# Cross-attention and routed experts: loads regrouped, and values, sums, ranks and marks of batch 0 placed earlier

## The diff under test

The host packs the loads differently: x in the order of its tile in memory, the query and key weights with the plain context in `w_first`, the value weights with the doubled context in `w_second`, both forms of the output weights in `w_out`, and the two row biases in `const`. Eleven loads ahead of the slots' blanking become eight, two of them on ScalarE's queue. The key bias is added on VectorE while it masks, without ScalarE's copy. The orders on TensorE, VectorE and ScalarE change as the diff shows.

```diff
@@ loads, sync
-            sp.dma_start(x_sb[:, 0:CB // 2, :], xv[:, 0:CB // 2, :]).then_inc(x_in[0], 16)
-            sp.dma_start(wq[:], w_query).then_inc(wq_in, 16)
-            sp.dma_start(w1st[:], w_first).then_inc(first_in, 16)
-            sp.dma_start(w2nd[:], w_second).then_inc(second_in, 16)
-            sp.dma_start(x_sb[:, CB:C, :], xv[:, CB:C, :]).then_inc(x_in[1], 16)
+            sp.dma_start(x_sb[:, 0:CB, :], x[:, 0:CB, :]).then_inc(x_in[0], 16)
+            sp.dma_start(xT[:, 0:S], x_cols[:, 0:S]).then_inc(xT_in[0], 16)
+            sp.dma_start(x_sb[:, CB:C, :], x[:, CB:C, :]).then_inc(x_in[1], 16)
+            sp.dma_start(cst[:], const).then_inc(cst_in, 16)
             sp.dma_start(xT[:, S:NTOK], x_cols[:, S:NTOK]).then_inc(xT_in[1], 16)
-            sp.dma_start(brow[:], rows_1.to_broadcast([P, D + E])).then_inc(brow_in, 16)
-            sp.dma_start(cst[:], const).then_inc(cst_in, 16)
-            sp.dma_start(wo_r[:, E:E + D], w_out).then_inc(wo_in, 16)
+            sp.dma_start(w3rd[:], w_out).then_inc(third_in, 16)
@@ mask_keys, vector (both batches now before the queries are scaled)
-                v.tensor_tensor(kblk[...], k_sb[...], w1st[:, KMASK:KMASK + HG]..., ALU.mult).then_inc(kblk_ok, 1)
+                v.scalar_tensor_tensor(kblk[...], k_ps[...], w1st[:, KB:KB + 1],
+                                       w1st[:, KMASK:KMASK + HG]..., ALU.add, ALU.mult).then_inc(kblk_ok, 1)
@@ vector, after the queries of batch 0
+            dve.wait_ge(cst_in, 16)
+            for b in range(B):
+                dve.wait_ge(v_ok, b + 1)
+                add_value_bias(b)
+            mask_values(0)
+            dve.wait_ge(wor_ok, 1)
+            v.tensor_copy(wo_r[:, 0:E], wor_ps).then_inc(wor_copied, 1)
             dve.wait_ge(x_in[1], 16)
             need(stats_first(range(CB, C)))
             need(moments_first(range(CB, C)))
             variance_first(range(CB, C))
-            dve.wait_ge(brow_in, 16)
-            (add_value_bias, mask_values(0) and the copy of wor_ps stood here)
@@ vector, slots of batch 0 and statistics of batch 1
             store_slots(0, s8)
+            need(float_slots(0))
+            for n in range(CB - 2):
+                mark_slots(n)
             for n in range(CB, C, 2):
                 ...
-            slots0_ok = float_slots(0)
             need(in_slots(0))
             ...
-            for n in range(CB - 2):
+            for n in range(CB - 2, CB):
                 mark_slots(n)
             choose(1)
             ...
-            mark_slots(CB - 2)
             dve.wait_ge(rank_ok, 2)
             ...
-            mark_slots(CB - 1)
-            low_part(0)
-            low_part(1)
             need(slots1_ok)
-            for n in range(CB, C):
-                mark_slots(n)
+            for i in range(2):
+                mark_slots(CB + 2 * i)
+                low_part(i)
+                mark_slots(CB + 2 * i + 1)
@@ scalar
-            act.dma_start(x_sb[:, CB // 2:CB, :], xv[:, CB // 2:CB, :]).then_inc(x_in_act, 16)
-            act.dma_start(xT[:, 0:S], x_cols[:, 0:S]).then_inc(xT_in[0], 16)
+            act.dma_start(w1st[:], w_first).then_inc(first_in, 16)
+            act.dma_start(w2nd[:], w_second).then_inc(second_in, 16)
-            a.activation(k_sb..., k_ps, ACT.Identity, bias=w1st[:, KB:KB + 1]).then_inc(k_sb_ok, 1)
-            for n in range(len(units)):
+            for n in range(len(units) - 1):
                 sigmoid(n)
             router_sigmoids(0)
+            sigmoid(len(units) - 1)
+            act.wait_ge(shift2_ok, 1)
+            normalise_x1(range(0, 2))
             ...
-            act.wait_ge(shift2_ok, 1)
-            normalise_x1(range(0, CB))
+            normalise_x1(range(2, CB))
@@ tensor
-            keep_warm(att[:], 6)
+            keep_warm(misc[:], 6)
             pe.wait_ge(cen_ok, 1)
-            pe.wait_ge(wq_in, 16)
-            mm(cen_ps, cen[:], wq[:], start=True, stop=True).then_inc(wqc_ps_ok, 1)
             pe.wait_ge(first_in, 16)
-            mm(k_ps, w1st[:, KW:KW + D], ctx2[:, :, 0:SK], start=True, stop=True).then_inc(k_ok, 1)
+            mm(cen_ps, cen[:], w1st[:, QW:QW + D + E], start=True, stop=True).then_inc(wqc_ps_ok, 1)
+            mm(k_ps, w1st[:, KW:KW + D], w1st[:, CTX:CTX + B * SK], start=True, stop=True).then_inc(k_ok, 1)
+            keep_warm(misc[:], 1)
             pe.wait_ge(wqc_ok, 1)
             project_q(0)
             project_q(1)
+            pe.wait_ge(second_in, 16)
+            values(0, 0)
             ...
             spread_scale(range(0, 2), scale_ps[0])
-            pe.wait_ge(second_in, 16)
-            values(0, 0)
+            values(0, 1)
             ...
             spread_scale(range(2, CB), scale_ps[1])
-            values(0, 1)
             values(0, 2)
-            values(1, 0)
+            for t in range(KT):
+                values(1, t)
             scores(0)
-            values(1, 1)
-            values(1, 2)
-            pe.wait_ge(q_scaled, 1)
-            mm(wor_ps, w2nd[:, ON:ON + D], irw[:, 0:E], start=True, stop=True).then_inc(wor_ok, 1)
-            pe.wait_ge(q_sb_ok, 2)
+            pe.wait_ge(third_in, 16)
+            mm(wor_ps, w3rd[:, ON:ON + D], irw[:, 0:E], start=True, stop=True).then_inc(wor_ok, 1)
             project_q(2)
             scores(1)
             attend(0, 0)
             scores(2)
+            attend(0, 1)
             ...
             spread_scale(range(CB, C), scale1_ps[:])
-            attend(0, 1)
+            attend(0, 2)
             scores(3)
-            attend(0, 2)
             residual(0)
             residual(1)
+            for n in range(2):
+                project_out(n)
+            for n in range(2, CB):
+                residual(n)
+            for n in range(2, CB):
+                project_out(n)
             scores(4)
-            project_out(0)
-            project_out(1)
-            residual(2)
-            residual(3)
-            project_out(2)
-            project_out(3)
             attend(1, 0)
             scores(5)
```

More of the change, by code:

```diff
@@ L49 @@
 LEAD = 3
-KW, KB, QB, OB = 0, D, D + 1, D + 2
+QW, KW = 0, D + E
+KB, QB, OB = KW + D, KW + D + 1, KW + D + 2
 KMASK = OB + 1
 CTX = KMASK + HG
[L55 to L59, removed]
+NFIRST = CTX + B * SK
+VW, CTX2, CTXN = 0, D, 2 * SK + 1
+NSECOND = D + B * CTXN
+ON, OT = 0, D
+NOUT = 2 * D + E
 RAW = E
@@ L69 @@
 TILE_NO = BASE + E
-NCONST = TILE_NO + NX
+BV = TILE_NO + NX
+SB = BV + D
+NCONST = SB + E
 TILES_PER = (1 - 2.0 ** -12) / P
@@ L83, in key_mask, with constants @@
     return t
-def constants():
+def constants(value_bias, router_bias):
     t = np.zeros((P, NCONST), np.float32)
@@ L99, in constants, with build_program @@
     t[:, TILE_NO:TILE_NO + NX] = P * np.arange(NX)
+    t[:, BV:BV + D] = value_bias
+    t[:, SB:SB + E] = router_bias
     return t
-def build_program(nc, x, x_cols, w_query, w_first, w_second, w_out, rows_1, const, weights, b2, out):
+def build_program(nc, x, x_cols, w_first, w_second, w_out, const, weights, b2, out):
     F32, F32R, BF16, I32 = mybir.dt.float32, mybir.dt.float32r, mybir.dt.bfloat16, mybir.dt.int32
@@ L119, in build_program @@
         w2nd = sb("w2nd", [P, NSECOND])
-        wq = sb("wq", [P, D + E])
         wqi = sb("wqi", [P, D + E + P])
-        wo_r = sb("wo_r", [P, E + D])
+        w3rd = sb("w3rd", [P, NOUT])
         cen = sb("cen", [P, P])
         cst = sb("cst", [P, NCONST])
-        brow = sb("brow", [P, D + E])
         tri_bf = sb("tri_bf", [P, 2 * P], BF16)
@@ L135, in build_program @@
         xn = sb("xn", [P, C, D])
-        k_sb = sb("k_sb", [P, B, SK])
         q_sb = sb("q_sb", [P, NTOK])
@@ L194, in build_program @@
         half_s = S // 2
-        k_ps, cen_ps = allp[:, 0, 0:B * SK], allp[:, 1, 0:D + E]
+        k_ps, cen_ps = att[:, 0:B * SK], allp[:, 5, 0:D + E]
         q0_ps = [allp[:, 2, 0:half_s], allp[:, 3, 0:half_s]]
         v_ps = allp[:, 4:6, :]
-        scale_ps = [att[:, 0:half_s], misc[:, 0:half_s]]
+        scale_ps = [allp[:, 0, 0:half_s], allp[:, 1, 0:half_s]]
         wor_ps = att[:, 0:E]
@@ L212, in build_program @@
         x1 = rows[:, :, RAW:RAW + D]
+        wo_r = w3rd[:, OT:OT + E + D]
         slots_dram = nc.dram_tensor("slots_dram", (NT * P, ROW), F32).ap()
-        x_in, x_in_act, xT_in = [sem(f"x_in{b}") for b in range(B)], sem("x_in_act"), [sem(f"xT_in{b}") for b in range(B)]
-        wq_in, first_in, second_in, wo_in, cst_in, brow_in = (sem("wq_in"), sem("first_in"), sem("second_in"), sem("wo_in"),
-                                                              sem("cst_in"), sem("brow_in"))
+        x_in, xT_in = [sem(f"x_in{b}") for b in range(B)], [sem(f"xT_in{b}") for b in range(B)]
+        first_in, second_in, third_in, cst_in = sem("first_in"), sem("second_in"), sem("third_in"), sem("cst_in")
         w_in, b2_in = sem("w_in"), sem("b2_in")
@@ L232, in build_program @@
```

(66 more changed lines are left out.)

## The computation

```python
q, k, v = proj(layernorm(x), Wq, bq), proj(ctx, Wk, bk), proj(ctx, Wv, bv)   # x (2,512,128), ctx (2,77,128)
attn = sigmoid(einsum('bhqd,bhkd->bhqk', q, k) / sqrt(8))                     # 16 heads of 8
x = x + einsum('bsd,ed->bse', merge(attn @ v), Wo) + bo
t = layernorm(x).reshape(1024, 128)
p = softmax(t @ switch_w + switch_b)                                         # 8 experts
e = argmax(p)
x = x + max(p) * (gelu(t @ w1[e] + b1[e]) @ w2[e] + b2[e])                   # w1 (8,128,512), w2 (8,512,128)
```

## Where the time went without the edit

| what | value |
|---|---|
| median of 3 runs | 83.29 us |
| profiled execution, own time | 82.96 us |
| its span in the profile | 81.1 us |
| PE busy | 65.0 us (80%) |
| PE weight load busy | 46.2 us (57%) |
| DVE busy | 41.6 us (51%) |
| ACT busy | 41.7 us (51%) |
| POOL busy | 31.7 us (39%) |
| chain that ended last, by engine | PE 57%, DMA 11%, DVE 8%, issue 8%, ACT 5%, POOL 4% |

### One profiled run, no edit

How to read it: one execution, slowest core, us unless ns; L and a number is a source line. 1 busy time by engine, 2 the same in 40 slices (tenths; PEclk the granted TensorE clock), 3 DMA queues, 4 the chain that set the end, 5 groups by cost and what they waited for, 6 DMA issues and landing times.

```text
span 81.1 us, 1522 instructions
## 1 busy us (share of the span) xinstructions
PE 65.0 (80%) x467; PEld 46.2 (57%) x467; DVE 41.6 (51%) x185; ACT 41.7 (51%) x109; POOL 31.7 (39%) x46
## 2 busy tenths in 40 slices
PE   3949979997994987519949899699999999999000
PEld 1238935152353243413415599599999999999000
DVE  0342299605129548898499602565855555453100
ACT  0613279584666092585950387616666665555000
POOL 6360007200002400278728840007786755444620
PEclk9999999999999999995699999999999999999965
DMA  0999999999970000000211111999999967111100
GB/s 7 259 340 334 280 184 333 422 410 416 414 289 4 0 0 0 0 0 33 71 33 33 41 67 38 251 314 305 269 235 354 366 232 274 63 40 32 59 1 0
DMA packets 10121, 13.79 MB, mean 170 GB/s; under 512 B 1017, under 2 KB 7548, under 8 KB 10112
## 3 DMA queue, kind: packets, MB, share of 16 engines
q1 hardware_dynamic: 8960, 12.22, 47.5%
q0 software_dynamic: 736, 1.07, 4.1%
q10 hardware_dynamic: 416, 0.39, 1.6%
HBM read 11.60 MB, written 2.54 MB: 174 GB/s over the span
## 4 chain that ended last, share of the span: by engine, by line
PE 57%; DMA 11%; DVE 8%; issue 8%; ACT 5%; POOL 4%; SPq 1%; POOLq 0%; DVEq 0%
PE allp L1013 12%; PE allp L849 8%; PE att L1024 7%; PE allp L1024 7%; PE att L864 5%; DMA w1st<-w_first 5%; PE misc L977 4%; DMA shared<-slots_dram 3%; POOL slots_dram L328 3%; DMA slots_dram<-rows,slot 3%; ACT shared L756 3%; PE allp L817 2%; ACT xn L767 2%; PE misc L822 2%; PE allp L879 1%
## 5 line engine op out<-in xcount | busy, mean ns | idle before, releaser
L805 ACT ACTIVATE shared<-allp,w_sb 128x128 f32<-128x128 f32 x60 | 17.0, 370 | 11.3 <-PE allp L1013 11.3
L334 POOL DMA_INDIRECT result<-shared x15 | 14.6, 976 | 15.1 <-DVE shared L699 7.2
L1013 PE MATMUL allp<-shared,w_sb 128*128 128x128 f32 x120 | 15.8, 276 | 0.4 <-ACT shared L797 0.4
L756 ACT ACTIVATE shared<-allp 103x1024 f32<-103x1024 f32 x12 | 11.6, 1020 | 7.0 <-PE allp L849 7.0
L1013 PEld LDWEIGHTS allp<-shared,w_sb 128*128 128x128 f32 x120 | 14.5, 192 | 0.8 <-ACT shared L797 0.8
L328 POOL DMA_INDIRECT slots_dram<-rows,slot x8 | 8.6, 1072 | 3.6 <-issue 2.1
L319 POOL TENSOR_TENSOR rows<-var_eps,half 128x2 f32<-128x2 f32 x4 | 2.8, 697 | 18.1 <-DVE var_eps L457 18.1
L977 PE MATMUL misc<-one_hot,xn 128*128 128x512 f32 x8 | 5.7, 828 | 3.8 <-ACT xn L767 2.6
L1024 PE MATMUL att<-w_sb,shared 128*128 128x128 f32 x64 | 8.5, 275 | 0.0
L1024 PEld LDWEIGHTS att<-w_sb,shared 128*128 128x128 f32 x64 | 7.8, 192 | 0.0
L849 PE MATMUL allp<-q_sb,kblk 32*103 32x512 f32 x48 | 6.7, 628 | 0.9 <-issue 0.4
(11 more groups left out here) (160 smaller groups left out, 94.1 us busy)
## 6 DMA issues: line engine op xcount, KB each, us to landing
w_sb<-weights SPq DMA_DIRECT2D x4, 1028.0 KB, 10.6
w_sb<-weights SPq DMA_DIRECT2D x7, 514.0 KB, 6.1
slots_dram<-blank SPq DMA_DIRECT2D x1, 990.0 KB, 8.5
shared<-slots_dram SPq DMA_DIRECT2D x1, 528.0 KB, 5.5
b_sb<-b SPq DMA_DIRECT2D x1, 512.0 KB, 13.8
b_sb<-b SPq DMA_DIRECT2D x7, 64.0 KB, 7.3
shared<-slots_dram SPq DMA_DIRECT2D x1, 264.0 KB, 3.0
xT<-tokens_T ACTq DMA_DIRECT2D x1, 256.0 KB, 4.0
```

The costliest lines, as they stand in the source:

```text
L334: gp.indirect_dma_start(out, bass.IndirectOffsetOnAxis(ap=srow[:, i, TOK:TOK + 1].bitcast(I32), axis=0), o_sb[:, i, :], None, bounds_check ...
L756: a.activation(probs[:, b, t, 2 * pr:2 * pr + 2, :], pair[n % NP][0:KR, :, :], ACT.Sigmoid, scale=float(DH) ** -0.5).then_inc(prob_ok, 1)
L805: a.activation(hT[:, i % 3, k * P:(k + 1) * P], h_ps[i % 2][:, k * P:(k + 1) * P], ACT.Gelu_apprx_tanh, bias=w_sb[:, i, WB + k:WB + k + 1] ...
L1013: ins = mm(h_ps[i % 2][:, k * P:(k + 1) * P], w_sb[:, i, W1 + k * P:W1 + (k + 1) * P], sxnT[:, i, :], start=True, stop=True)
```

## A guess before measuring

The prediction took the kernel as bound by a chain through the start, attention with batch 0's routing, and batch 1's routing, with the experts behind. Sum: 83.3 - 2.0 + 0.7 - 1.3 = 80.7 us, between 79.2 and 82.3.

## Timing with the edit

Run time went down by 3.6%.

The changed kernel took 80.17 us (median of 4 executions, 79.77 to 81.1) against 83.14 us before (4 executions, 82.32 to 83.4). The ratio is 0.964, with a 95% interval from 0.953 to 0.975: faster. Run again later beside the experiments (6 and 11 executions), it took 80.78 us against 82.99; the ratio is 0.975 (0.963 to 0.988), whose interval reaches across 2%. Both ratios leave out executions more than 1.5% above the fastest of the same kernel. Over all executions of this study the medians are 80.6 us (10 of the changed kernel) and 83.2 us (22 of the kernel before), 2.6 us apart. Single executions of one kernel differ by some 2 to 3 us, which is why the traces have to carry the explanation.

The account below looks back on a forecast made before the run.

Parts of the forecast that it names:

- 2.0 in attention: Attention: with batch 0's projection ahead of the fifth scores, batch 1's first products on the probabilities start at about 24.2, not 26.25.
- 0.7 for marks in the way: Attention: marking two tiles, 0.86 us, now stands before batch 1's statistics and gives back some 0.7 us.
- 1.3 at the ranks: Routing of batch 1: ranks came 1.4 us late behind batch 0's direct products; running those before gains 1.3 us.
- The weights land about 1.2 us sooner: Start: the transfer carrying the first key product's weights, issued first on its own queue, lands about 1.2 us sooner.
- The first scores gain 0.4 us only: Start: centring, one warming and two more value products stand in front, so first scores gain only about 0.4 us.
- The reload and all behind it keep their length: After routing: the reload of the slots at 49.23 and all behind it move along with unchanged length.
- The strongest way in which it could have been slower: Start: larger transfers land no sooner and TensorE stays at half clock through first scores; about 84.3 us; slower by over 2%: 0.07.
- its 1.0 and 1.1 us: Start, slower case: 1.0 us for the products put in front and 1.1 us for the scores at half clock.

## Looking back

### Why the prediction was right

The prediction was 80.7 us, from 83.3 less 2.0 in attention, plus 0.7 for marks in the way, less 1.3 at the ranks. The kernel took 80.17 us, and the medians over all executions are 2.6 us apart, which is the sum of the three terms. That they agree to a tenth is partly luck, since what the first scores gained depended on the execution.

The main cause of the outcome is that GpSimd's scatter of batch 1, with the reload and the experts behind it, comes 2.3 us sooner after the first scores (29.10 us behind them against 31.38), of which 1.65 to 2.24 us reach the last products of the chain. Three things bring it: batch 0's output projection stands ahead of the fifth scores, the value products are done ahead of the first scores, and batch 1's ranks no longer wait behind direct products at half rate. How soon the first scores themselves come is the second part, and there the change and TensorE's rate at the start are mixed. The ten traces, one execution each (us; the query products are the first long group on TensorE; the last three columns are counted from the first scores; the last is the start of the chain's last products):

| kernel | own time | query products | first scores at | batch 1's first products with the values | batch 1's first scatter | last products |
|---|---|---|---|---|---|---|
| before | 82.96 | 1.91 | 11.18 | 15.07 | 31.38 | 62.11 |
| before, nine warming products for six | 83.44 | 1.91 | 11.91 | 15.07 | 31.02 | 61.85 |
| changed, first trace | 79.78 | 1.13 | 9.57 | 13.36 | 29.10 | 60.46 |
| changed, second trace | 80.59 | 2.04 | 10.79 | 13.35 | 29.09 | 60.14 |
| changed, weights issued third | 82.26 | 1.91 | 12.60 | 13.35 | 29.09 | 59.98 |
| changed, TensorE busy ahead of the ranks | 80.84 | 2.05 | 11.31 | 13.35 | 29.09 | 59.87 |
| changed, old order around the projection | 80.61 | 1.10 | 9.77 | 14.61 | 30.34 | 61.16 |
| changed, marks put back late | 79.99 | 1.10 | 9.88 | 13.36 | 28.68 | 60.02 |
| changed, marks late, TensorE busy | 80.68 | 2.05 | 11.70 | 13.35 | 28.69 | 59.32 |
| changed, old order and marks late | 80.04 | 1.10 | 9.92 | 14.60 | 29.81 | 60.44 |

Batch 1's first products with the values come 1.7 us sooner after the first scores in every trace with the new order, whatever the rate at the start. With only that order put back they waited 1.05 us for VectorE again and came 1.25 us later; the other 0.47 us are there with the loads, the start and the values alone. This part of the cause is shown by traces; in time the run with the old order (80.99 us) is not set off from the changed kernel.

The first scores are less certain. With the weights issued third in place of first, everything else as changed, the kernel took 82.27 us against 80.78, and the last products of its chain came 1.65 us later than in the second trace of the changed kernel. But that order of loads puts the first scores 1.42 us behind those of the kernel before, so the 1.65 us are not a net gain. In the seven traces with the weights issued first they began at 9.57 to 9.92 us where the query products ran at full rate and at 10.79, 11.31 and 11.70 where they did not, against 11.18 before.

Step by step:

- *The weights land about 1.2 us sooner.* Right in the main: the first product that needs them began at 4.6 to 4.8 us in six of the seven traces that have this order of loads, against 5.93 before, but at 5.22 in the changed kernel's first trace, a gain of 0.7 us.
- *The first scores gain 0.4 us only.* Not settled. It was 0.4 us in the second trace of the changed kernel and 1.6 us in the first, where the query products took 1.13 us against 1.91; in the two traces in which the half rate lasted longest the first scores came 0.1 and 0.5 us later than before. What the prediction's sum lacked was this state of TensorE's clock as a term of its own: with the same instructions it is worth up to 2.1 us.
- *Batch 1's products with the values at 24.2, a gain of 2.0 us.* They began at 22.93 in the first trace and at 24.14 in the second. The second has 2.11 us of gain, 1.72 us of it behind the first scores.
- *Two marks ahead of batch 1's statistics give back 0.7 us.* Right: from the first scores to the first statistics of batch 1 it is 20.75 us with them and 20.14 without, 0.6 us.
- *The ranks gain 1.3 us, since the direct products no longer stand in front of them.* This is the step that holds only in part. It was 1.3 us against the kernel before, whose direct products ran at half rate (3.28 us at a granted clock of 0.59): batch 1's slots came late and the scatter waited 1.52 us, of which 1.2 us are gone now. Little more could be won there, since GpSimd works on batch 0's scatter until 38.33 while the slots are ready at 37.81. In the execution traced with the marks put back late, the products ran at full rate and took 1.98 us; the ranks still stood behind them, the scatter had 0.41 us of idle time, and the span was 77.7 us against 77.8. With the marks late and TensorE kept busy ahead of those products the kernel took 80.79 us, like the changed kernel's 80.78. So the early marks and ranks protect against a half clock; a gain beyond that is not shown.
- *The reload and all behind it keep their length.* Off by 0.4 to 0.5 us: from the issue of the reload to the last products of the chain it was 24.06 us before, and 24.52 and 24.48 in the two traces of the changed kernel. The direct products had moved less (TensorE began the first expert 2.92 us earlier, the reload was issued 3.72 us earlier), and with the wait at tile 4, the first that comes by the reload, down from 0.8 to 0.2 us TensorE caught up with the last part of the reload at tile 7.

The strongest way in which it could have been slower was larger transfers that land no sooner while TensorE stays at half clock. The half rate did come in some executions, and in two traces it put the first scores at 11.31 and 11.70 us, later than before; but the weights landed sooner in all seven traces with the weights issued first, and these two executions still took 80.84 and 80.68 us. The 84.3 us that the prediction gives for this case cannot be worked out again from it: 83.3 with its 1.0 and 1.1 us is 85.4, and the gain set against them is not itemised.

What stays open: how much of the 2.6 us is the change of order and how much a start at full rate that comes more often. Four of the seven traces with the weights issued first had the query products at full rate and neither of the two with the old loads, which is too few to tell chance from effect. The changed kernel has one warming product more, whose effect was not measured alone, and with nine warming products in place of six the kernel before took 81.57 us against 83.56, nearly as much as the whole change wins, though its one trace does not show where. Nor do the medians divide the gain between loads and projection, since executions of one kernel lie up to 3 us apart and the kernels compared had 4 to 11 of them.

### What to carry to other kernels

Two traces of one kernel can differ by as much as a change is worth, here 2.1 us at the first scores among traces with the same instructions up to there. Count from a common event (here the first scores) before a stage is credited with a gain: from there on the steps of attention agreed to 0.01 us. Look for the load that the first product waits for and put it first in a queue: where nothing behind takes up slack, what is lost there comes through nearly whole, here 1.65 of 1.69 us. And when a product on a shared engine stands in front of a small result that another engine waits for, ask whether it is the order or the rate that hurts: keeping the engine busy may do what a new order does.

### What the runs showed of the hardware

TensorE's rate at the start differs between executions of the same instructions. After the same six warming products, which end at 4.11 us in every trace of the changed kernel, the query products took 1.13 us in one and 2.04 us in the other, and it was the one that had idled longer (1.11 against 0.54 us) that was quick. Over the seven traces with the same loads and start they took 1.1 us in four and 2.0 us in three, and in two of these three the first scaling products behind them were slow as well (0.91 and 1.06 us against 0.61). The windows view gives a granted clock of 1.00 from 4 to 8 us in all of them, so there the rate has to be read from the durations; that it is the clock is argued from the factor of near two, not shown. The Trainium skill, page "TensorE: Matmul & The Clock Gate", section "What's actually happening", says that the gate judges activity in a window that runs freely and does not begin with the kernel, so that the point of the rise depends on the phase. That the traces differ agrees with it, but no run here shows the phase. The same section of the Trainium skill puts the spread of that point at 500 ns either way. Here the products were quick from 5.2 us in one trace and still slow at 8.5 us in another, so the spread of this case is the larger, and the measurement decides.

Ahead of the direct products the records do show the fall. TensorE was idle from 32.1 to 35.4 us in the changed kernel, and the granted clock was 0.50 from 36 to 40 us; with twelve warming products in that gap it was 1.00, and the same four entries took 1.96 us in place of 3.76. It was no fixed consequence of a gap: TensorE was idle for 2.6 us ahead of these products both in the kernel before, where they took 3.28 us and the granted clock was 0.59 from 36 to 40 us, and in the one with only the loads, the start and the values as changed, where they took 1.98 us and it stayed at 1.00.

GpSimd's indirect scatters went out one per 1.3 us at best: in all eight traces of kernels with the changed loads batch 1's first scatter comes 5.4 to 5.6 us after batch 0's first, four scatters later. Once the slots are ready in time, this rate sets the reload, and earlier ranks bring it nothing.
